# One graph-attention and product-key block: who makes the diagonals, where graph steps stand, how the prologue is cut

**Trace summary.** How to read it: one execution, slowest core, us unless ns; L and a number is a source line. 1 busy time by engine, 2 the same in 40 slices (tenths; PEclk the granted TensorE clock), 3 DMA queues, 4 the chain that set the end, 5 groups by cost and what they waited for, 6 DMA issues and landing times.

```text
span 4541.9 us, 73946 instructions
## 1 busy us (share of the span) xinstructions
PE 3919.0 (86%) x22455; PEld 3157.5 (70%) x22455; DVE 3517.7 (77%) x12690; ACT 2319.1 (51%) x6477; POOL 3165.1 (70%) x3340
## 2 busy tenths in 40 slices
PE   3477678788888888888899999999999999999998
PEld 3266566666676667677677777777777777777776
DVE  7788878887887888788787777877777777787772
ACT  3366666666666677676533334334343343434333
POOL 0376677777766676676777777777777777777773
PEclk8788888998988899999999999999999999999999
DMA  2355455555555555455443333333333333333332
GB/s 73 89 159 152 146 156 161 168 160 159 166 152 165 152 171 172 150 184 158 147 121 105 120 106 105 120 106 119 106 105 119 105 120 106 106 120 106 106 106 70
DMA packets 281694, 592.29 MB, mean 130 GB/s; under 512 B 60480, under 2 KB 165056, under 8 KB 280000
## 3 DMA queue, kind: packets, MB, share of 16 engines
q0 software_dynamic: 159744, 436.42, 32.5%
q1 hardware_dynamic: 121536, 150.96, 10.6%
HBM read 572.85 MB, written 14.29 MB: 129 GB/s over the span
## 4 chain that ended last, share of the span: by engine, by line
PE 54%; POOL 13%; ACT 12%; DVE 12%; issue 8%; DMA 1%; DVEq 0%; POOLq 0%; ACTq 0%
PE ps L709 24%; POOL big L561 13%; PE ps L746 10%; PE ps L731 8%; ACT big L911 7%; PE ps L637 4%; PE ps L736 3%; DVE big L1135 2%; PE ps L639 2%; DMA big<-adj_cols 1%; PE ps L723 1%; ACT big L973 1%; ACT big L949 1%; PE ps L696 1%; ACT big L898 1%
## 5 line engine op out<-in xcount | busy, mean ns | idle before, releaser
L561 POOL DMA_INDIRECT big<-kv_table,row_no x3328 | 3159.8, 949 | 1283.6 <-issue 1019.3
L709 PE MATMUL ps<-big 128*128 128x256 f32 x6656 | 1606.9, 403 | 275.0 <-ACT big L911 189.6
L709 PEld LDWEIGHTS ps<-big 128*128 128x128 f32 x6656 | 1345.4, 204 | 527.9 <-ACT big L911 219.5
L1377 DVE TENSOR_SCALAR_CACHE_REDUCE big<-ps 128x512 f32<-128x512 f32 x576 | 398.3, 692 | 559.6 <-PE ps L731 553.6
L731 PE MATMUL ps<-big 128*128 128x512 f32 (+3 forms) x1568 | 729.9, 576 | 116.8 <-DVE big L1377 109.7
L962 ACT ACTIVATE big<-big,nmax 128x512 f32<-128x512 f32 (+3 forms) x784 | 520.5, 665 | 605.2 <-DVE nmax L1393 604.9
L746 PE MATMUL ps<-big 128*128 128x128 f32 x5616 | 754.0, 278 | 39.7 <-ACT big L973 36.1
L746 PEld LDWEIGHTS ps<-big 128*128 128x128 f32 x5616 | 683.8, 192 | 70.8 <-ACT big L973 65.0
L973 ACT COPY big<-ps 128x512 f32<-128x512 f32 (+3 forms) x784 | 413.9, 543 | 485.2 <-PE ps L736 483.9
L1135 DVE SCALAR_TENSOR_TENSOR big<-ps,neg_d,big 128x256 bf16<-128x256 f32 x1352 | 543.2, 475 | 81.6 <-ACT big L898 78.9
L731 PEld LDWEIGHTS ps<-big 128*128 128x128 f32 x1568 | 242.9, 193 | 381.1 <-DVE big L1377 372.0
(11 more groups left out here) (150 smaller groups left out, 4178.1 us busy)
## 6 DMA issues: line engine op xcount, KB each, us to landing
big<-adj_cols SPq DMA_DIRECT2D x338, 256.0 KB
big<-kv_table,row_no POOLq DMA_INDIRECT x3328
kv_spill<-big SPq DMA_DIRECT2D x48, 256.0 KB, 4.6
big<-kv_spill SPq DMA_DIRECT2D x8, 1536.0 KB, 7.1
big<-kv_spill SPq DMA_DIRECT2D x8, 1280.0 KB, 6.9
big<-kv_spill SPq DMA_DIRECT2D x8, 1024.0 KB, 5.7
big<-kv_spill SPq DMA_DIRECT2D x8, 768.0 KB, 4.9
big<-kv_spill SPq DMA_DIRECT2D x8, 512.0 KB, 4.3
```

Source lines behind the costliest of these rows:

```text
L561: nc.gpsimd.indirect_dma_start(rows_of(n)[:, k, :], None, kv_table[:, :], bass.IndirectOffsetOnAxis(ap=row_no[:, n.ring, k:k + 1], axis=0) ...
L709: mm = pe.matmul(ps[:, B_KV, 0:256], diag[:, n.d, k, :], rows[:, k, :], start=(k == 0), stop=(k == TOPK - 1))
L1377: nc.vector.tensor_scalar(prob[:, c * 512:c * 512 + w], ps[:, bank, 0:w], SCALE, None, ALU.mult, ALU.max, accum_out=smax[:, c:c + 1]).then ...
```

**Timings so far.**

- median of 3 runs: 4544.44 us (4539.16 to 4544.84)
- the profiled execution, its own time: 4543.68 us
- its span: 4541.9 us, granted TensorE clock 0.947
- busy: PE, DVE, ACT, POOL: 3919.0 (86%), 3517.7 (77%), 2319.1 (51%), 3165.1 us (70%)
- 1481 to 1658 us (eight early slots): PE, DVE, ACT, POOL busy: 149.81, 142.93, 120.65, 123.54 us; clock 0.93
- 2300 to 3000 us (late): PE, DVE, ACT, POOL busy: 677.10, 545.47, 274.83, 529.58 us; 560 gathers; clock 1.00
- gap of POOL between two gathers of one unit: 0.30 us

**Computes.**

```python
def gnn(x, adj, W, a, gamma, beta):          # x is layer-normed
    h = (x @ W).reshape(n, 4, 32)
    src, dst = h . a[:32], h . a[32:]        # per head
    e = src[:, :, None] + dst.T[None]
    e = where(e > 0, e, 0.2 * e)
    attn = softmax(where(adj[:, None] > 0, e, NEG_INF))
    return layernorm(einsum(attn, h)) * gamma + beta
def ffn(x, Wq_pk, pk_keys, Wq, keys_table, values_table, Wo):   # x is layer-normed
    q = (x @ Wq).reshape(b, n, 8, 128) * 128 ** -0.5
    kv_scores, ind = product_key_top16(x, Wq_pk, pk_keys)       # two top-16, their 256 sums, top-16, softmax
    k = einsum('bnhk,bnhkd->bnhd', kv_scores, keys_table[ind])
    v = einsum('bnhk,bnhkd->bnhd', kv_scores, values_table[ind])
    attn = softmax(causal(einsum('bihd,bjhd->bhij', q, k)))
    return einsum('bhij,bjhd->bhid', attn, v) @ Wo
x = x + gnn(layernorm(x), adj, ...)
x = x + ffn(layernorm(x), ...)
```

**Patch.**

- The early units' diagonals are made by VectorE in one operation, as in late units; ScalarE's `diagonals` goes. ScalarE makes the masks of a slot all at its end.
- Of a slot's graph steps the last one or two are kept back and put between the pieces of the next unit's logits (row tiles 4 to 11).
- The first layer norm runs in two parts (tiles 0 to 11, then the rest), the input is loaded in two parts, and transposes and products by W follow part by part.
- In the prologue the masks of the first 13 pairs are kept and used by both passes; the casts of the first two split parts go to ScalarE, and two buffers alternate.
- The output rows of tiles 0 to 23 are stored before the last two tiles are done.

```diff
+    def kept_steps(v):
+
+        if v < 0 or v + 1 >= UA:
+            return range(0)
+        r = steps_of(v)
+        return r[len(r) - min(len(r), chunks[unit(v + 1).t] - 1):]
+
+    def own_steps(v):
+        r = steps_of(v)
+        return r[:len(r) - len(kept_steps(v))]
+
     def steps_done(v):
         return 2 * T if v < 0 else slot_end[min(v, GSLOTS - 1)]
 
+
+    def mask_no(q):
+        return q if q < PAIRS else q - PAIRS
+
     def masks_done(v):
-        return (steps_done(v) + 1) // 2
+        return mask_no((steps_done(v) + 1) // 2)
...
+        scaled = [big[:, o_pk + k * SC:o_pk + (k + 1) * SC].rearrange("p (t h n) -> p t h n", t=T // 2, h=GH) for k in range(2)]
+        assert 2 * SC <= 2 * NH * (P + NK) and PAIRS * 2 * W2 <= o_h
+        first_masks = big[:, 0:PAIRS * 2 * W2].bitcast(BF16).rearrange("p (b k m n) -> p b k m n", b=PAIRS, k=2, m=2)
+
+        def mask_pair(n, k):
+
+            return first_masks[:, n, k, :, :] if n < PAIRS else masks[:, n % RM, k, :, :]
...
+        T1 = 12
+        order = ([("x", c) for c in range(T1 // 4)] + [("h", c) for c in range(T1 // HT)]
+                 + [("x", c) for c in range(T1 // 4, CH)] + [("h", c) for c in range(T1 // HT, HF)])
         F_WC = CH + HF
+        assert order[F_WC - 9] == ("x", T1 // 4)
         F_HS = F_WC + 2 * NH // 4
         F_END = F_HS + 1
 
@@ -439,18 +469,17 @@
         F_DEND = F_DD + GH * CH
 
         def by_dve(f):
-            return f % 2 == 1 and not F_WC <= f < F_END
+            return f % 2 == 1 and not F_WC <= f < F_END and f >= F_WC - 9
...
         @block.sync
         def _(sp):
-            sp.dma_start(xres[:], x).then_inc(x_in, 16)
+            for k, (t0, t1) in enumerate(((0, T1), (T1, T))):
+                sp.dma_start(xres[:, t0:t1, :], x[:, t0:t1, :]).then_inc(x_in[k], 16)
             for dst, src in ((w_ext[:, 0:P], gnn_w), (a_sb, a_both)):
                 sp.dma_start(dst, src).then_inc(w_in, 16)
             for dst, src in ((wqpk_sb, wqpk_t), (pk_sb, pk_t), (gamma_sb[:], gamma), (beta_sb[:], beta),
@@ -478,6 +508,7 @@
             def load_pair(q):
 
                 p, i = divmod(q, PAIRS)
+                p += p > 0
                 if q >= RA:
                     sp.wait_ge(mask_ready, q - RA + 1)
                 src = adj_t[2 * i * P:(2 * i + 2) * P, (p // 2) * W2:(p // 2 + 1) * W2].rearrange("(m p) n -> p m n", p=P)
@@ -530,9 +561,13 @@
 
             for h in range(2, NH):
                 load_early(h, TA // 2, UA + (h - 1) * NL)
+            out_tiles = out.rearrange("(t p) c -> p t c", p=P)
+            sp.wait_ge(y_added, NU - 2)
+            sp.dma_start(out_tiles[:, 0:T - 2, :], xres[:, 0:T - 2, :]).then_inc(out_done, 16)
             sp.wait_ge(y_added, NU)
-            sp.dma_start(out.rearrange("(t p) c -> p t c", p=P), xres[:]).then_inc(out_done, 16)
+            sp.dma_start(out_tiles[:, T - 2:T, :], xres[:, T - 2:T, :]).then_inc(out_last, 16)
             sp.wait_ge(out_done, 16)
+            sp.wait_ge(out_last, 16)
 
...
-                if n.late:
-                    pe.wait_ge(diag_late, n.u - UA + 1)
-                else:
-                    pe.wait_ge(diag_ready, n.u + 1)
+                pe.wait_ge(diag_ready, n.u + 1)
...
+                kept, steps = (kept_steps(v - 1), own_steps(v)) if graph else ((), ())
                 turned = block_at(v - 3) if graph else None
                 if turned is not None:
                     x3_turn(turned, v)
@@ -766,6 +800,8 @@
                         out_part(before)
                     if c == min(1, chunks[n.t] - 1):
                         scores(ahead)
+                    if c < len(kept):
+                        graph_step(kept[c])
...
+            empty(0, F_WC - 9)
+            act.wait_ge(var_ready, 2)
+            nc.scalar.activation(stat[:, 2, T1:T], stat[:, 1, T1:T], ACT.Sqrt, bias=eps[:], scale=1.0 / P).then_inc(std_ready, 1)
+            empty(F_WC - 9, F_HS)
             act.wait_ge(offs_ready, 1)
             nc.scalar.activation(v_fac[:, 0, :, :], d_off[:], ACT.Exp).then_inc(fac_ready, 1)
             nc.scalar.activation(v_fac[:, 1, :, :], d_off[:], ACT.Exp, scale=ALPHA).then_inc(fac_ready, 1)
             act.wait_ge(offs_ready, 2)
             nc.scalar.activation(u_fac[:], u_fac[:], ACT.Exp).then_inc(fac_ready, 1)
+            empty(F_HS, F_END)
...
-            def diagonals(n):
-
-                act.wait_ge(wts_ready, n.u + 1)
-                if n.u >= 2:
-                    act.wait_ge(kv_ps, n.u - 1)
-                for k in range(TOPK):
-                    ins = nc.scalar.activation(diag[:, n.d, k, :], ident[:], ACT.Copy, scale=wts[:, n.ring, k:k + 1])
-                ins.then_inc(diag_ready, 1)
...
-            def slot(n, nxt, ahead, diag_for=None, early_masks=None, late_masks=None, kept=None):
+            def slot(n, nxt, ahead, late_masks=None, kept=None, roots=()):
                 act.wait_ge(nmax_ready, n.u + 1)
                 if kept is not None:
                     x3_keep(kept)
@@ -961,8 +995,8 @@
                     w = min(512, (n.t + 1) * P - c * 512)
                     nc.scalar.activation(prob[:, c * 512:c * 512 + w], prob[:, c * 512:c * 512 + w], ACT.Exp,
                                          bias=nmax[:], accum_out=rpart[:, c:c + 1]).then_inc(exp_done, 1)
-                if early_masks is not None:
-                    mask_pairs(*early_masks)
+                for b, k in roots:
+                    block_root(b, k)
...
-                if diag_for is not None and not diag_for.late:
-                    diagonals(diag_for)
                 if late_masks is not None:
                     mask_pairs(*late_masks)
 
             def early_part(graph):
                 for u in range(AHEAD):
                     weights(unit(u))
-                for u in range(2):
-                    diagonals(unit(u))
                 keys_values(unit(0), False)
                 for v in range(UA):
                     if graph:
                         a, b = masks_done(v), masks_done(v + 1)
-
-                        mid = max(a, min(b, RM + steps_done(v - 1) // 2))
-                        slot(unit(v), unit(v + 1), unit(v + AHEAD), unit(v + 2), (a, mid), (mid, b), block_at(v - 3))
-                        for k in range(2):
-                            if block_at(v - k) is not None:
-                                block_root(block_at(v - k), k)
+                        slot(unit(v), unit(v + 1), unit(v + AHEAD), (a, b), block_at(v - 3),
+                             [(block_at(v - 1 - k), k) for k in range(2) if block_at(v - 1 - k) is not None])
                     else:
-                        slot(unit(v), unit(v + 1), unit(v + AHEAD), unit(v + 2))
+                        slot(unit(v), unit(v + 1), unit(v + AHEAD))
 
             act.wait_ge(wide_ready, 1)
             general = act.value_load(wide[0:1, 0:1], min_val=0, max_val=1)
             with act.If(general < 1):
-                mask_pairs(0, 2 * PAIRS)
+                for i, (g, part) in enumerate(parts):
+                    half, k = divmod(g, 2)
+                    act.wait_ge(scaled_ready, i + 1)
+                    nc.scalar.copy(split_sb[:, half * (T // 2):(half + 1) * (T // 2), :, k, part, :], scaled[g % 2]).then_inc(part_ready, 1)
+                    if i % 2:
+                        mask_pairs(2 * (i // 2), 2 * (i // 2) + 2)
+                mask_pairs(8, PAIRS)
                 block_root(0, 0)
                 block_root(0, 1)
                 x3_keep(0)
-                mask_pairs(2 * PAIRS, masks_done(0))
+                mask_pairs(PAIRS, masks_done(0))
...
+            def less_mean(k, t0, t1):
+                dve.wait_ge(x_in[k], 16)
+                after(mark(nc.vector.tensor_reduce(stat[:, 0, t0:t1], xres[:, t0:t1, :], AX_X, ALU.add)))
+                after(mark(nc.vector.tensor_scalar(stat[:, 0, t0:t1], stat[:, 0, t0:t1], 1.0 / P, None, ALU.mult)))
+                after(mark(nc.vector.tensor_tensor(xn[:, t0:t1, :], xres[:, t0:t1, :], part_bc(0, t0, t1), ALU.subtract)))
+
+            def variance(t0, t1):
+                after(mark(nc.vector.tensor_tensor(sq[:, t0:t1, :], xn[:, t0:t1, :], xn[:, t0:t1, :], ALU.mult)))
+                nc.vector.tensor_reduce(stat[:, 1, t0:t1], sq[:, t0:t1, :], AX_X, ALU.add).then_inc(var_ready, 1)
+
+            def scaled_rows(k, t0, t1):
+                dve.wait_ge(std_ready, k + 1)
+                after(mark(nc.vector.reciprocal(stat[:, 3, t0:t1], stat[:, 2, t0:t1])))
+                nc.vector.tensor_tensor(xn[:, t0:t1, :], xn[:, t0:t1, :], part_bc(3, t0, t1), ALU.mult).then_inc(xn_ready, 1)
+
+            less_mean(0, 0, T1)
+            variance(0, T1)
+            less_mean(1, T1, T)
+            scaled_rows(0, 0, T1)
+            variance(T1, T)
+            scaled_rows(1, T1, T)
...
+            def split_all():
 
                 n = T // 2
-                for t0 in (0, n):
+
+                def begin(g):
```

(146 more changed lines are left out.)

**Effect.** Run time went up by 0.68%.

The changed kernel took 4573.27 us (median of 4 runs, 4571.28 to 4575.7), the kernel before 4542.72 us (4539.16 to 4544.84): ratio 1.0068, 95% interval 1.0051 to 1.0086: 0.7% slower, a small loss, but clear of the noise. The forecast was 4440 us, faster, with a range of 4385 to 4500 us.

What follows compares the result with a forecast made beforehand. The prediction took the 96 early units to be held by a chain of waits, not one full engine, with GpSimd's gathers as floor. It summed 4544 - 70 (early slots) - 30 (prologue) - 4 (store) = 4440 us, range 4385 to 4500.

Steps and rivals of the forecast that it cites:

- VectorE level with GpSimd, 171 us for eight slots: Early units: VectorE's work grows from 143 to 161 us, its waits shrink to 10; 171 against 177 us, 70 us over 91 slots.
- The other side: Early slots: VectorE fills and its waits for TensorE's logits stay; up to 1 us more a slot, 4600 us; slower 0.09.
- The diagonals' wait vanishes: Early units: TensorE's 185.6 us of waiting for ScalarE's diagonals vanish, as VectorE makes them a slot earlier in one operation.
- Graph steps between the pieces: Early slots: graph steps between logits pieces fill TensorE only and only help it keep ahead.
- Prologue, 30 us: Before the first gather: factors, split and gate steps all get shorter, so the first gather, at 165.09 us, moves up 30 us.
- The factors: Prologue: the factors come some 5 us earlier.
- the split: Prologue: the split, 37.5 us before, loses casts to ScalarE, some 10 us.
- the gates: Prologue: with masks reused in the second pass, 52 gate steps run at about 0.8 us each, not awaiting adjacency loads; some 15 us.
- The last store, 4 us: End of the kernel: the early store of output rows takes some 4 us off.

**Why the prediction was wrong.**

The work is done in 208 units, one for each head and row tile of 128 rows; the first 96 of them are the early units, and the stretch of time of one is its slot. A unit's logits come in pieces of up to 512 columns, one piece in row tiles 0 to 3, two in 4 to 7, three in 8 to 11. The diagonals are those of the weights with which TensorE sums the gathered rows.

**Main cause.** The change moved the early units' diagonals from ScalarE to VectorE, which sets the pace of many early slots already and of most with this work added. With that one part put alone into the kernel before, it took 4603.75 us against 4541.15, 62.6 us more. With the diagonals left out of the changed kernel, it took 4439.73 us against 4573.27: VectorE's diagonals cost 133.5 us there. ScalarE's cost less: the changed kernel with its diagonals back on ScalarE, and ScalarE's masks made in two parts as before, took 4491.17 us, 51.4 more than without diagonals. That is far less than 133.5. TensorE waits 157.1 us for ScalarE's diagonals in that kernel (from 300 to 2250 us; 185.6 in the kernel before), so most of such waiting does not lengthen the kernel.

**VectorE level with GpSimd, 171 us for eight slots.** The step that failed. The forecast had VectorE's work grow from 143 to 161 us in eight slots (right: 143.75 to 161.05 measured) and its idle time shrink from 34 us to 10. It shrank to 29.3. Most of the 34 us were no slack waiting to be filled: 23.3 us were waits for pieces of logits (10.1 for the first pieces, 9.5 for the second, 3.6 for the third), and 10.7 the rest, small gaps between dependent instructions in the main. The diagonals stand before the third piece and filled only its 3.6 us. The wait for the second piece comes round in each slot whoever makes the diagonals, because VectorE must empty the one bank before TensorE fills it, and it grew to 12.7 us; the 10.7 us stayed. So a stretch of 177.7 us became 190.3, not 171. Over the early units the forecast gained 70 us and the chip lost 62.8. The forecast also took the 6 us of one stretch for all 91 slots, but the loss differs with the pieces: 4.0 us in row tiles 0 to 3, 22.6 in 4 to 7, 36.2 in 8 to 11. The question to ask of an idle share was what ended it, and the list of waits had the answer: VectorE for pieces of logits, not for diagonals.

**The other side, named and priced too low in chance.** The prediction gave as the way to the other side that VectorE's waits stay, up to 1 us more per slot and 4600 us. That is what happened (0.65 us per slot), but with a chance of 9% for slower. In the trace before, two slots in which VectorE also did a block's extra work (from 1669.5 us) already ran without a wait for TensorE between one unit and the next, at 24.8 and 25.2 us each, far above GpSimd's 20.05, and in 12 of the 32 units of row tiles 8 to 11 VectorE came to the first piece when it was ready; in the changed kernel in 23.

**The diagonals' wait vanishes.** Right: with VectorE making them TensorE waits for none. When nobody makes diagonals, the changed kernel's early units take 67.0 us less than those of the kernel before, and the whole takes 4439.73 us. That this is nearly the 70 us and the 4440 of the forecast is a coincidence, but it tells how the sum erred: it came to what the kernel takes with VectorE's operation for nothing.

**Graph steps between the pieces.** The forecast gave them no term, and without them the kernel took 4575.04 us against 4573.27: no difference.

**Prologue, 30 us.** Right in kind, 21.2 us measured. The factors gained 7.1 us (5 forecast), the split 6.9 (10), and the gates 7.2 (15). The gates do run at 0.8 us a step now, 43 us for the 52 steps, but it was 50 us before and not 57 or so: they had waited less than I took it.

**The last store, 4 us.** 6.7 us less from VectorE's last choice of rows to the end. The late part, for which the forecast had no term, gained 4.5 us: a gather takes 945 ns in the mean there and took 948 before, and a unit's 16 gathers 20.005 us instead of 20.046 (medians), which makes 4.3 us over 106 units.

**Off the sum.** No term spoke of the masks. With VectorE's diagonals, holding them back to a slot's end cost nothing visible (VectorE's gates waited 0.3 us for masks from 300 to 2250 us, and the early units took 2134.6 us with the whole change and 2132.4 with the diagonals' move alone), but it cost 66.7 us once ScalarE makes the diagonals (4557.91 against 4491.17 us). The best of what was tried keeps the diagonals on ScalarE, the masks in two parts, and the rest of the change: 4491.17 us, 49.8 us below the kernel before.

The operation's length needed no estimate: it stands in the late part at 2.29 us. The Trainium skill, "VectorE: DVE Perf Modes", section "The TRN2 errata — SBUF-src ops pay a fixed extra latency per instruction", gives (N+151)/0.96 ns for an fp32 tensor_tensor add. Taken for this product, which reads one operand from PSUM, that is an estimate of 2291 ns for N = 2048; the trace agrees, with 2291 ns here.

**What to carry to other kernels.**

Before work goes to an engine that is idle 20% of a stage, list what ends its idle pieces and whether they recur with the new work in place; here the waits for a round trip through a single buffer did (9.5 us in eight slots before, 12.7 after), and are better counted as busy. Then check whether the engine goes from one unit to the next without a gap: if so it sets the pace, and most of each microsecond given to it is lost (15.4 of 17.4 us in eight slots with three pieces of logits). The place matters too: the same 2.29 us cost 48 us more over 32 units when moved from the wait for the last piece to behind the maximum, which left that wait idle. And when undoing one part gains less than expected, look for a second part tuned to the first.

**What the runs showed of the hardware.**

TensorE's clock makes the round trip longer once VectorE is late. After 5.51 us without work TensorE ran a piece of logits at half its rate. Two stretches of the trace after, columns as in the windows above, the granted clock third from the end:

```profile
1702.00:1704.00 2.00, 1.81 (x12) 1.08 (x11) 1.97 (x2) 1.72 (x3) 1.39 (x3) 1.00 0.34 107
1709.20:1712.50 3.30, 3.19 (x7) 1.76 (x8) 1.33 (x7) 0.00 (x0) 2.58 (x3) 0.50 0.86 271
```

Clock 0.50 is 1.2 GHz, 1.00 is 2.4. A piece of 512 columns (two matmuls) took 1.02 us in the first stretch and 2.08 us in the second, and the wait of VectorE for that piece, the second of its unit, was 1.90 us. The kernel before has both cases. These are VectorE's second pieces in two of its slots:

```profile
1701.66 0.69 DVE L1377 TENSOR_SCALAR_CACHE_REDUCE big<-ps 128x512 f32<-128x512 f32 x1 [1.90 <-PE ps L731]
...
1723.63 0.69 DVE L1377 TENSOR_SCALAR_CACHE_REDUCE big<-ps 128x512 f32<-128x512 f32 x1 [0.95 <-PE ps L731]
```

Ahead of the first TensorE had stood still for VectorE for 4.47 us, and the granted clock was 0.50; ahead of the second for 0.57 us, and it was 1.00. Waits over 1.5 us for the second piece came in 6 of the 32 units of row tiles 8 to 11 before, in 12 after, and in 21 with the diagonals behind the maximum; the granted clock of eight of these slots was 0.94, 0.88 and 0.87. That two levels exist and that idleness brings the lower one is what the Trainium skill states too ("TensorE: Matmul & The Clock Gate", section "What's actually happening"); the rows agree.

GpSimd's pace hardly moved: 16 gathers in 20.00 to 20.06 us in the late part of every kernel (medians), whatever the early part did. The small step in it goes with the kernel and not with the run: 948 and 949 ns a gather from 2600 to 4200 us in the kernel before and in the same with the diagonals moved, 945 ns in the changed kernel and the five made from it.
